# Column sums of SHIFT and SCALE on VectorE for three chunks, and a new order of the first projections

### What does this kernel compute?

```python
mod = (_silu(c) @ wmod).reshape(8, 6, 1, 512)
sa, ca, ga, sb, cb, gb = (mod[:, i] for i in range(6))
ga, gb = (sign(g) * max(abs(g), 0.25) for g in (ga, gb))
h = layernorm(x) * (1 + ca) + sa
q, k, v = split(h @ w_qkv)                      # 16 heads of 128
x = x + ga * (softmax(q @ k.T / sqrt(128)) @ v) @ w_o
h = layernorm(x) * (1 + cb) + sb
x = x + gb * ((silu(h @ Wgate.T) * (h @ Wup.T)) @ Wdown.T)   # integer weights with scales, hidden 1408
```

### Which lines change?

Both columns of chunks 1 to 3 are now summed by VectorE over the four blocks, so each operation is 256 columns wide, and TensorE takes one product with ones for SHIFT and one for SCALE1. For chunk 2 GpSimd makes the first block's product, so VectorE has 4, 3 and 4 operations. VectorE's order becomes: sum 1, sum 2 (with the reading of chunk 1's columns after its first operation), sum 3 (the same with chunk 2's), low part 0, reading of chunk 3's columns, low parts 1 to 3. All columns go to bank 7, the partial sums to bank 6. The rounding of head 0's weights of v moves from ScalarE to GpSimd. TensorE projects q and k of head 0 in a new order, the products with the high part of h ahead of those with the low part.

```diff
@@ -44,6 +44,8 @@
 DVE_COLS = (1, 2, 3)
+POOL_FIRST = 2
+COL_OPS = {1: KT, 2: KT - 1, 3: KT}
 ROW_GA, PAIR_0, PAIR_1, ROW_GB = range(4)
 MOD_GA, MOD_SB, MOD_CB, MOD_GB = range(4)
@@ -51,7 +53,7 @@
 BANK_K, BANK_QV, BANK_E, BANK_SUM = 4, 5, 6, 7
 BANK_WIDE = 4
-BANK_PART = 4
+BANK_COLS, BANK_PART = 7, 6
 AHEAD = 4
@@ -142,7 +144,9 @@
         hid_hl = v_hl
         down = hF
         part, gate_sign = silu[:, 0, :], silu[:, 1, :]
-        cols_part = {k: gate_sign[:, n * P:(n + 1) * P] for n, k in enumerate(DVE_COLS)}
+        cols_part = {1: gate_sign[:, 0:2 * P], 2: gate_sign[:, 2 * P:4 * P], 3: v_sum[:, 0:2 * P]}
+        cols_part = {k: held.rearrange("p (a m) -> p a m", a=2) for k, held in cols_part.items()}
+        pool_product = v_sum[:, 2 * P:4 * P].rearrange("p (a m) -> p a m", a=2)
         raw = w_int[:, :].rearrange("p (r n) -> p r n", r=RAW)
         spare = wqkv_raw[:, :, :, :, :].rearrange("p b a k n -> p b (a k n)").bitcast(i32)
         staged = as_f32(w_int[:, :])
@@ -250,9 +254,9 @@
             return FOLD_FROM <= u < LAST
-        def bank_cols(k):
-
-            return 6 + k % 2
+        def colparts(k):
+
+            return sum(COL_OPS[c] for c in DVE_COLS if c <= k)
         def bank_v(h):
@@ -413,12 +417,18 @@
                                        ALU.subtract).then_inc(s_hlo_pool, 1)
+            pool.wait_ge(s_cs, 1)
+            pool.wait_ge(d_cols[POOL_FIRST], 16)
+            pool.tensor_scalar(pool_product, cols_in[:, POOL_FIRST, 0, :, :], cS[:, 0:1], None, ALU.mult).then_inc(s_colpool, 1)
             for a in range(2):
                 pool.wait_ge(d_w0[a], 16)
                 pool.tensor_copy(w_hl[:, 0, HI, a * D:(a + 1) * D],
                                  wqkv_raw[:, 0, a, :, :].rearrange("p k n -> p (k n)")).then_inc(s_w0hi, 1)
                 pool.wait_ge(s_w0hi, a + 1)
                 split_part(0, a).then_inc(s_wqklo, 1)
+            pool.wait_ge(d_w0[2], 16)
+            pool.tensor_copy(w_hl[:, 0, HI, 2 * D:3 * D],
+                             wqkv_raw[:, 0, 2, :, :].rearrange("p k n -> p (k n)")).then_inc(s_wvhi, 1)
             split_wv(0)
             split_wqk(1)
             for u in range(LAST):
@@ -459,11 +469,6 @@
             act.wait_ge(s_const, 6)
             act.activation(ones_r[:, :], ident[:, :], ACT.Copy, scale=0.0, bias=1.0).then_inc(s_ones, 1)
-            def wv_hi0():
-                act.wait_ge(d_w0[2], 16)
-                act.activation(w_hl[:, 0, HI, 2 * D:3 * D], wqkv_raw[:, 0, 2, :, :].rearrange("p k n -> p (k n)"),
-                               ACT.Copy).then_inc(s_wvhi, 1)
-
             def wqk_hi(h):
                 act.wait_ge(d_wqk[h % 2], 16 * ((h + 1) // 2))
                 if h >= 2:
@@ -472,6 +477,7 @@
                                wqkv_raw[:, h % 2, 0:2, :, :].rearrange("p a k n -> p (a k n)"), ACT.Copy).then_inc(s_wqkhi, 2)
             def wv_hi(h):
+                act.wait_ge(s_wvhi, h)
                 act.wait_ge(d_wv[h % 2], 16 * ((h + 1) // 2))
                 if h >= 2:
                     act.wait_ge(s_v, h - 1)
@@ -592,7 +598,6 @@
                                bias=mod1[:, k, SHIFT:SHIFT + 1]).then_inc(s_hF, 1)
                 act.wait_ge(s_hF, k + 1)
                 act.activation(hT_hl[:, HI, k, :], ps[k][:, :], ACT.Copy).then_inc(s_hhi, 1)
-            wv_hi0()
             q_hi(0)
             k_hi(0)
             wqk_hi(1)
@@ -838,22 +843,28 @@
             def col_part(k, between=None):
-                n = DVE_COLS.index(k)
                 dve.wait_ge(d_cols[k], 16)
                 dve.wait_ge(s_cs, 1)
-                total = ps[BANK_PART][:, n * P:(n + 1) * P]
-                cols = lambda j: cols_in[:, k, j, SCALE1, :]
-                dve.tensor_scalar(total, cols(0), cS[:, 0:1], None, ALU.mult).then_inc(s_colpart, 1)
+                total = ps[BANK_PART][:, k % 2 * 2 * P:(k % 2 + 1) * 2 * P].rearrange("p (a m) -> p a m", a=2)
+                cols = lambda j: cols_in[:, k, j, :, :]
+                if k == POOL_FIRST:
+                    dve.wait_ge(s_colpool, 1)
+                    dve.scalar_tensor_tensor(total, cols(1), cS[:, 1:2], pool_product, ALU.mult, ALU.add).then_inc(s_colpart, 1)
+                else:
+                    if k > 1:
+                        dve.wait_ge(s_colpart, colparts(k - 1))
+                    dve.tensor_scalar(total, cols(0), cS[:, 0:1], None, ALU.mult).then_inc(s_colpart, 1)
                 if between:
                     between()
-                for j in range(1, KT):
-                    dve.wait_ge(s_colpart, KT * n + j)
+                first = KT - COL_OPS[k] + 1
+                for j in range(first, KT):
+                    dve.wait_ge(s_colpart, colparts(k) - KT + j)
                     dve.scalar_tensor_tensor(total if j < KT - 1 else cols_part[k], cols(j), cS[:, j:j + 1], total,
                                              ALU.mult, ALU.add).then_inc(s_colpart, 1)
             def mod1_cols(k):
                 dve.wait_ge(s_cols, k + 1)
-                dve.tensor_tensor(mod1[:, k, :], ps[bank_cols(k)][:, 0:2 * SPREAD:SPREAD], shift_scale0[:, :],
+                dve.tensor_tensor(mod1[:, k, :], ps[BANK_COLS][:, 0:2 * SPREAD:SPREAD], shift_scale0[:, :],
                                   ALU.add).then_inc(s_mod1, 1)
             def h_lo_first(k):
@@ -877,12 +888,10 @@
             mod1_cols(0)
             col_part(1)
             col_part(2, lambda: mod1_cols(1))
+            col_part(3, lambda: mod1_cols(2))
             h_lo_first(0)
-            mod1_cols(2)
-            col_part(3)
-            h_lo_first(1)
             mod1_cols(3)
-            for k in range(2, KT):
+            for k in range(1, KT):
                 h_lo_first(k)
             row_part(ROW_GA, range(KT - 1))
             q_lo(0)
@@ -1040,11 +1049,10 @@
                                     stop=stop and n == len(steps) - 1)
                 return ins
-            def project_first_q(his, los, start, stop, of_his=(HI, LO)):
-
-                steps = [(k, (w, HI)) for k in his for w in of_his] + [(k, (HI, LO)) for k in los]
-                return products_of_h(ps[BANK_QV][:, :], lambda p, k: w_hl[:, 0, p, k * DH:(k + 1) * DH], 0, slice(0, S),
-                                     steps, start, stop)
+            def project_first(a, steps, start=False, stop=False):
+
+                return products_of_h(ps[(BANK_QV, BANK_K)[a]][:, :], lambda p, k: w_hl[:, 0, p, a * D + k * DH:a * D + (k + 1) * DH],
+                                     0, slice(0, S), steps, start, stop)
             def project(a, h, bank, blocks=range(KT)):
@@ -1142,12 +1150,12 @@
             def modulation_col(k, a):
-                column = ps[bank_cols(k)][:, a * SPREAD:(a + 1) * SPREAD]
-                if k >= 2 and a == SHIFT:
-                    pe.wait_ge(s_mod1, k - 1)
-                if k in DVE_COLS and a == SCALE1:
-                    pe.wait_ge(s_colpart, KT * (DVE_COLS.index(k) + 1))
-                    ins = pe.matmul(column, cols_part[k], ones[:, :].broadcast_to([P, SPREAD]), start=True, stop=True)
+                column = ps[BANK_COLS][:, a * SPREAD:(a + 1) * SPREAD]
+                if k >= 1 and a == SHIFT:
+                    pe.wait_ge(s_mod1, k)
+                if k in DVE_COLS:
+                    pe.wait_ge(s_colpart, colparts(k))
+                    ins = pe.matmul(column, cols_part[k][:, a, :], ones[:, :].broadcast_to([P, SPREAD]), start=True, stop=True)
                 else:
                     pe.wait_ge(d_cols[k], 16)
                     for j in range(KT):
@@ -1252,27 +1260,29 @@
                         ins.then_inc(s_xT, 1)
             modulation_col(1, SHIFT)
             modulation_col(1, SCALE1)
+            hh, lh, hl = (HI, HI), (LO, HI), (HI, LO)
+            q, kk = 0, 1
+            pe.wait_ge(s_w0hi, 1)
+            project_first(q, [(0, hh)], start=True)
             modulation_col(2, SHIFT)
-            pe.wait_ge(s_w0hi, 1)
-            project_first_q([0], [], True, False, (HI,))
             modulation_col(2, SCALE1)
+            pe.wait_ge(s_wqklo, 1)
+            project_first(q, [(0, lh), (1, hh), (1, lh)])
+            pe.wait_ge(s_w0hi, 2)
+            project_first(kk, [(0, hh), (1, hh)], start=True)
             modulation_col(3, SHIFT)
-            pe.wait_ge(s_wqklo, 1)
-            project_first_q([0], [0], False, False, (LO,))
-            project_first_q([1], [], False, False)
             modulation_col(3, SCALE1)
-
-            first_k = (lambda p: w_hl[:, 0, p, D:D + DH]), (lambda p: hT_hl[:, p, 0, :])
-            pe.wait_ge(s_w0hi, 2)
-            product(ps[BANK_K][:, :], *first_k, True, False, ((HI, LO), (HI, HI)))
-            project_first_q([], [1], False, False)
+            project_first(q, [(2, hh), (2, lh)])
+            project_first(kk, [(2, hh)])
+            project_first(q, [(0, hl)])
             pe.wait_ge(s_wqklo, 2)
-            product(ps[BANK_K][:, :], *first_k, False, False, ((LO, HI),))
```

(14 more changed lines are left out.)

### Where does the old version spend its time?

How to read it: one execution, slowest core, us unless ns; L and a number is a source line. 1 busy time by engine, 2 the same in 40 slices (tenths; PEclk the granted TensorE clock), 3 DMA queues, 4 the chain that set the end, 5 groups by cost and what they waited for, 6 DMA issues and landing times.

```text
span 309.3 us, 4240 instructions; the slowest of 8 cores (307.7 to 309.3 us)
## 1 busy us (share of the span) xinstructions
PE 302.1 (98%) x1442; PEld 253.6 (82%) x1442; DVE 225.9 (73%) x406; ACT 186.8 (60%) x357; POOL 127.7 (41%) x112
## 2 busy tenths in 40 slices
PE   7899999999999999999999999999999999999994
PEld 7788888888888888888878888888887999888883
DVE  2888888878788877969888867759787958333335
ACT  5468468767768686765586695855782437353210
POOL 1153845889564555637275645553610210000000
PEclk9999999999999999999999999999999999999999
DMA  7992992266542961555243341300410009500003
GB/s 184 299 327 66 243 259 90 62 210 186 183 150 70 284 220 67 176 210 192 80 155 110 132 162 46 136 0 0 141 64 0 3 0 291 220 1 2 0 0 140
DMA packets 12727, 39.90 MB, mean 129 GB/s; under 512 B 1824, under 2 KB 2080, under 8 KB 12192
## 3 DMA queue, kind: packets, MB, share of 16 engines
q1 hardware_dynamic: 12272, 39.21, 40.9%
q10 hardware_dynamic: 432, 0.40, 0.4%
HBM read 38.55 MB, written 1.05 MB: 128 GB/s over the span
## 4 chain that ended last, share of the span: by engine, by line
PE 77%; issue 18%; DMA 2%; DVE 1%; ACT 1%; POOL 0%; POOLq 0%; SPq 0%
PE bank L1023 71%; DMA res<-x 2%; PE bank L1039 1%; PE bank L1154 1%; PE bank L1101 1%; PE bank L1250 1%; PE bank L1163 0%; ACT hF L549 0%; PE bank L1150 0%; PE bank L1104 0%; PE bank L1129 0%; POOL hT_hl L412 0%; ACT prob L586 0%; PE bank L1134 0%; POOLq L80 0%
## 5 line engine op out<-in xcount | busy, mean ns | idle before, releaser
L1023 PE MATMUL bank<-hT_hl,w_hl 128*128 128x512 f32 (+1 forms) x676 | 153.1, 382 | 0.0
L1023 PEld LDWEIGHTS bank<-hT_hl,w_hl 128*128 128x128 f32 x676 | 123.4, 188 | 24.8 <-issue 0.4
L380 POOL TENSOR_TENSOR w_hl<-wqkv_raw,w_hl 128x512 fp32r<-128x512 f32 x48 | 61.7, 1298 | 32.4 <-ACT w_hl L471 28.7
L1023 PE MATMUL bank<-wo_hl,v_hl 128*128 128x512 f32 x208 | 50.5, 390 | 0.0
L502 ACT ACTIVATE bank<-bank,neg_max 128x512 f32<-128x512 f32 x62 | 40.7, 657 | 11.4 <-DVE neg_max L716 11.4
L1023 PE MATMUL bank<-k_hl,q_hl 128*128 128x512 f32 x192 | 46.1, 389 | 0.0
L1023 PEld LDWEIGHTS bank<-wo_hl,v_hl 128*128 128x128 f32 x208 | 38.9, 188 | 8.0
L716 DVE TENSOR_REDUCE neg_max<-bank 128x1 f32<-128x512 f32 x64 | 42.0, 687 | 0.8 <-PE bank L1023 0.7
L1023 PEld LDWEIGHTS bank<-k_hl,q_hl 128*128 128x128 f32 x192 | 36.0, 188 | 7.5
L401 POOL TENSOR_TENSOR wo_hl<-wo_raw,wo_hl 128x512 fp32r<-128x512 f32 x16 | 20.6, 1296 | 30.2 <-ACT wo_hl L485 30.2
L406 POOL TENSOR_TENSOR v_hl<-v_sum,v_hl 128x512 fp32r<-128x512 f32 x15 | 19.4, 1296 | 25.1 <-ACT v_hl L532 24.9
(11 more groups left out here) (140 smaller groups left out, 388.3 us busy)
## 6 DMA issues: line engine op xcount, KB each, us to landing
w_int<-wffn SPq DMA_DIRECT2D x15, 768.0 KB, 5.8
wqkv_raw<-wqkv SPq DMA_DIRECT2D x15, 512.0 KB, 5.6
wqkv_raw<-wqkv SPq DMA_DIRECT2D x18, 256.0 KB, 3.5
wo_raw<-wo SPq DMA_DIRECT2D x16, 256.0 KB, 3.5
wqkv_raw<-wffn SPq DMA_DIRECT2D x3, 768.0 KB, 5.3
w_int<-wmod_cols SPq DMA_DIRECT2D x4, 512.0 KB, 9.7
hF<-wmod_rows SPq DMA_DIRECT2D x4, 512.0 KB, 9.2
res<-x SPq DMA_DIRECT2D x4, 256.0 KB, 5.4
```

The lines of the kernel that those rows point to most:

```text
L380: return pool.tensor_tensor(w_hl[:, h % 2, LO, cols], wqkv_raw[:, h % 2, a, :, :].rearrange("p k n -> p (k n)"), as_f32(w_hl[:, h % 2, HI, ...
L1023: ins = pe.matmul(out_, lhsT_hl(left), rhs_hl(right), start=start and n == 0, stop=stop and n == len(passes) - 1)
```

### How fast was the old version?

| what | value |
|---|---|
| time, median of 3 runs | 310.83 us (310.83 to 310.85) |
| profiled execution, device time | 311.19 us |
| its span, slowest core (all: 307.7 to 309.3) | 309.3 us |
| granted TensorE clock of the cores | 0.998 to 1.0 of full |
| TensorE busy | 302.1 us (98%) |
| VectorE busy | 225.9 us (73%) |
| ScalarE busy | 186.8 us (60%) |
| GpSimd busy | 127.7 us (41%) |

### Did it help?

Change in run time: +0.89%.

The changed kernel takes 313.39 us (median of 4 runs) against 310.84 us: ratio 1.0089, 95% interval 1.0066 to 1.0112, so it is slower by 0.9%, about 2.8 us by the ratio (2.55 us between the medians). I had forecast slower, 312.1 us, with a range that ended at 313.3 us.

The account below looks back on a forecast made before the run. TensorE was taken to bound the kernel; 3.1 us of waits less 2.0 us of removed work gave 1.1 us, and with the later low parts +1.3 us was taken: 312.1 us, range 310.8 to 313.3 us.

Parts of the forecast that it names:

- The bound: TensorE is busy nearly all the time to the first score product at 25.84 us, then to the end.
- The wide operations: VectorE's column operations on 256 columns take about 0.48 us, 0.52 us with the gap; eleven of them in a chain.
- The chain and the waits: VectorE reads chunk 3's columns at about 21.1 us, before 19.61; TensorE waits about 1.2, 1.1 and 0.8 us for the sums.
- 3.1 - 2.0: TensorE before the first scores: three waits less the SHIFT work removed from it, 1.1 us later.
- The low parts of q and k: On VectorE they end 1.3 to 1.5 us later, behind the row sums, and the first scores wait for them.
- fits into its idle time: GpSimd's added product was claimed to fit into GpSimd's idle time; no size given.
- avoids only waits that are mostly absent now: TensorE's new order of projections was claimed to avoid only waits mostly absent before the change; no size given.
- The other side: VectorE's steps or round trips are shorter, TensorE is fed from 16 us: 309.5 us; faster by over 0.2% had chance 0.14.

### Why was the prediction wrong: right waits, but priced at full clock?

**The main cause.** Moving the second column of three chunks from TensorE to VectorE made VectorE's sums twice as wide and left TensorE idle in front of each; on five of the eight cores of the profiled execution TensorE then fell to 1.2 GHz (granted clock 0.50) for 3 to 7 us. With idle transposes in those waits, and nothing else changed, the kernel took 1.0023 times the time before instead of 1.0089: about 2.1 of the 2.8 us are the lower clock (1.3 to 2.8 us), and 0.7 us is what the waits cost at the full clock, less the work that TensorE no longer has. With one of the two columns put back on TensorE the ratio was 1.0010 (0.9995 to 1.0025), and the clock was 1.00 through this stage on all eight cores of the profiled execution.

**The bound: right.** I said that TensorE is busy nearly all the time up to the first score product, and to the end after it, so that what moves that product moves the end. From it to the end of the span it was 283.4 to 284.3 us on every core, before and after.

**The wide operations: right, but for one.** I priced 256 columns at 0.48 us between the rows of 128 and 512 columns; they took 0.48 to 0.49 us. The one that reads GpSimd's product took 0.64 to 0.72 us on seven of eight cores; with the idle transposes, four otherwise undisturbed cores had it at 0.49, 0.67, 0.70 and 0.72 us and the first scores at the same 13.1 us after the reading of chunk 0's columns, so that did not matter.

**The chain and the waits: right in size, at the full clock.** I had chunk 3's columns read 7.6 us after chunk 0's; on the cores that kept the clock it was 7.3 to 7.6 us (before: 6.1 us). I had waits of 1.2, 1.1 and 0.8 us; on core 4 they were 1.45, 0.93 and 0.59 us. I had the first scores 1.3 us later; on cores 4, 6 and 7 they came 13.3 to 13.6 us after VectorE's reading of chunk 0's columns, 1.0 to 1.3 us more than the 12.3 us that is common before. With the idle transposes it was 13.4 us in the mean against 12.5 us before, and the kernel lost 0.7 us (0.4 to 1.0), so the 1.3 us was itself somewhat high: without the clock the time would have been below the 312.1 us that I gave.

**The step that failed: the sum, "3.1 - 2.0", with every TensorE duration taken from rows at full clock.** The sum was three waits of 3.1 us in all less 2.0 us of work taken away. Before, TensorE had at most one wait of 0.7 us in this stage, on one core; I didn't ask what three waits of about 1 us do to the clock, and put that at nothing. On the slowest core TensorE was busy 0.85 us of the stretch from 12 to 14 us and 0.72 us of the next; the granted clock then was 0.50 up to 22 us, five projections took 2.48 us instead of 1.41 and a chunk's two column products (four records) 1.14 instead of 0.66. These products stand before the next reading of the columns, so the time from chunk 0's to chunk 3's reading grew to 8.2 to 10.2 us on the cores whose clock fell (on the slowest, 1.25 us of it is a late landing of its columns). What the clock took in all is the 2.1 us above. The Trainium skill, "TensorE: Matmul & The Clock Gate", Part 1, says that a gate ahead of the array lets it run at half rate or full rate according to how busy it has lately been; the trace agrees with the two levels, 0.50 and 1.00. By that rule alone a change that takes work from a full TensorE has a second price.

**The low parts of q and k: right as far as it shows.** I had them 1.3 to 1.5 us later. On cores 4, 6 and 7 k's low part ended 13.1 to 13.4 us after the reading of chunk 0's columns, against 11.9 to 12.4 us on seven cores before, and the first scores began 0.2 us behind it. TensorE's own products ended at about that time too, so whether the scores waited for the low part stays open.

**GpSimd's product "fits into its idle time": wrong, though it pays.** It started when chunk 2's columns landed (14.50 us on the slowest core), took 0.93 us, VectorE waited 0.43 us for it, and the rounding of q's first weights began at 15.38 instead of 14.47 us. Yet taking it back, with the idle transposes holding the clock, raised the ratio from 1.0023 to 1.0055.

**That the new order of projections "avoids only waits that are mostly absent now": wrong.** They were absent before, but the wide sums create them: with the old order under the wide sums the ratio was 1.0161. What counts in the new order is that both column products of a chunk stand together, so that on the slowest core a ready sum is read 1.4 us later and not 3.0 us, both at the lower clock.

**The other side.** I gave 309.5 us if TensorE kept most of its 2.0 us. It could not: with the clock held, one wide operation of 0.52 us more on VectorE moved the scores by 0.53 us, so VectorE's chain set the pace and work taken from TensorE only became idle time.

**What stays open.** On some cores VectorE waited for the columns to land: 1.25 us on the slowest core after, and 0.5 us and more on two or three cores each of the kernels with one operation more, with the old order, and with SHIFT back on TensorE; not on the cores of the kernel with idle transposes nor, beyond 0.2 us, before. No load ahead of them was changed; whether this is chance I can't say, and it is part of the slowest core's loss. It isn't what the fall of the clock needs: core 0 fell with no such wait. In the kernel with SHIFT back on TensorE the first scores come 0.5 us later in the mean than before (13.0 against 12.5 us after the reading of chunk 0's columns), within the interval of its time; TensorE's waits for q's late weights on seven of eight cores are the likely cause, as the eighth has 12.2 us, but no run takes them away.

### What carries over to other kernels?

Work taken from a saturated engine is a gain only if the engine that receives it was not the one it will then wait for; follow the receiver's chain first. When a change opens waits on TensorE, price the products after them at both clock levels, from rows at either. If such waits can't be closed, idle products in a bank that nobody reads then can hold the clock: here they gave back about 2 us of 2.8, while leaving the column on TensorE gave back nearly all.

### What did the runs show of the hardware?

The fall of the clock came and went by core within one execution of the same program. Core 4's TensorE was busy 1.13, 1.15, 1.23 and 1.41 us in the four 2-us stretches from 12 us on and stayed at 1.00:

```profile
12.00:14.00 2.00, 1.13 (x11) 0.89 (x9) 1.60 (x5) 1.13 (x2) 0.20 (x1) 1.00 0.95 308
14.00:16.00 2.00, 1.15 (x5) 0.71 (x5) 1.57 (x4) 0.48 (x2) 1.91 (x3) 1.00 1.04 323
```

Core 1, busy 0.85 and 0.72 us in these two, fell. The busy time of these stretches does not sort the cores, though: core 0, busy 0.90 and 1.31 us, fell, and core 6, busy 1.11 and 0.91 us, did not. The spans show the fall only in part: 309.4 to 309.6 us on cores 4, 6 and 7, 310.2 to 311.5 us on four that fell, but 309.3 us on core 3, which fell too and had read chunk 0's columns first of all, at 11.39 us.

VectorE's operation with two operands in SBUF (`cols(1)` and GpSimd's product) took 0.72 us where GpSimd's rounding had just begun beside it (the first two rows, slowest core of the changed kernel), against 0.49 us for the other wide ones and 0.49 us for itself on core 2 of the kernel with idle transposes, before GpSimd's rounding began (the last two):

```profile
15.38 0.61 POOL L425 CAST w_hl<-wqkv_raw 128x512 fp32r<-128x512 f32 x1
15.56 0.72 DVE L852 SCALAR_TENSOR_TENSOR bank<-w_int,cS,v_sum 128x256 f32<-128x256 f32 x1 [0.43 <-POOL v_sum L422]
...
14.05 0.49 DVE L852 SCALAR_TENSOR_TENSOR bank<-w_int,cS,v_sum 128x256 f32<-128x256 f32 x1 [0.26 <-POOL v_sum L422]
...
14.67 0.61 POOL L425 CAST w_hl<-wqkv_raw 128x512 fp32r<-128x512 f32 x1 [0.75 <-DMA wqkv_raw<-wqkv]
```

The Trainium skill, "SBUF — State Buffer", section "SBUF: two separate sides", says that a VectorE operation with two SBUF inputs and a GpSimd operation that reads SBUF take one pair of ports in turn. The trace agrees in direction; the added time was 0.23 us, where 0.43 us of the rounding's 0.61 us were left. In the kernel with idle transposes the same operation began 0.17 to 0.22 us behind the rounding on five cores and took 0.67 to 0.72 us, and 0.42 us behind it on one and took 0.49 us: each time it ended 0.89 to 0.91 us after the rounding's start, as if it could begin its work some 0.41 us (an estimate, 0.90 less 0.49) into the rounding.
